# Attention scores by 64-row tiles, and head sums on TensorE

### What does this kernel compute?

```python
qkv = jnp.einsum('bchw,oc->bohw', x, w_qkv)
...
k = jnp.concatenate([kh + rel_h, kw + rel_w], axis=-1).reshape(-1, WIN * WIN, d)
sim = jnp.einsum('bid,bjd->bij', q, k)
attn = jax.nn.softmax(sim, axis=-1)
out = jnp.einsum('bij,bjd->bid', attn, v)
...
x = x + _L0_conv_ref(_gn(x), ...)
```

### What was edited?

- The two parts of keys and queries are stored twice, so that the 32 rows of a head hold its 8 channels times the four pairs of parts. Queries are loaded into a tile that holds zeros where the other head of a pair lies, with the window index innermost; the multiplication by the mask goes.
- A score product uses 64 rows (two heads) instead of 128. Its count stays, 16 per window.
- POOL copies each window's values into a tile of zeros with each head's channels in their own place. PE multiplies each head's probabilities (64 columns) with these and sums the heads in PSUM: 32 matmuls of 64 columns instead of 8 of 256 (the trace records each float32 matmul as two). One addition to x is left on DVE.
- DVE evacuates three of the four transposed tiles, ACT one.

```diff
         k_part = [sb(f"k_part{i}", [P, PROWS, PCOLS], F16) for i in range(2)]
-        q_part = [sb(f"q_part{i}", [P, NWIN, Q64], F16) for i in range(2)]
+        q_part = [sb(f"q_part{i}", [P, NGY, Q64, NROW], F16) for i in range(2)]
         k_pairs = sb("k_pairs", [P, Q, PROWS, PCOLS], F16)
-        q_pairs = sb("q_pairs", [P, Q, NWIN, Q64], F16)
+        q_wide = sb("q_wide", [P, Q, NGY, 2, Q64, NROW], F16)
...
         relhw = sb("relhw", [P, WIN, WIN])
+        rel_high = sb("rel_high", [P, WIN, WIN], F16)
         rel_pairs = sb("rel_pairs", [P, WIN, WIN], F16)
-        half = sb("half", [P, 2])
-        hm = sb("hm", [P, HEADS])
-        hm_wide = sb("hm_wide", [P, 2, HEADS, Q64], F16)
+        half = sb("half", [P, 3])
         inside = sb("inside", [P, 2])
         vrow = [sb(f"vrow{g}", [P, 4, P]) for g in range(NVG)]
-        qw = [sb(f"qw{i}", [P, Q, HEADS, Q64], F16) for i in range(QWRING)]
         vs = [sb(f"vs{i}", [HK, 2, P]) for i in range(VSRING)]
+        vm = [sb(f"vm{i}", [HK, 2, HEADS, P]) for i in range(VMRING)]
         nmx = [sb(f"nmx{i}", [P, Q, 2]) for i in range(2)]
...
-        def mask(eng, ops, w, p):
-
-            if w % NROW == 0:
-                eng.wait_ge(pairs_in[w // NROW], 32 * PAIRS)
-
-            wait(eng, scores_ready, 2 * (w - QWRING) + p + 1)
-            own = slice(2 * p, 2 * p + 2)
-            ops.tensor_tensor(qw[w % QWRING][:, own, :, :], q_pairs[:, own, w, :].unsqueeze(2).broadcast_to([P, 2, HEADS, Q64]),
-                              hm_wide[:, :, :, :], ALU.mult).then_inc(masked[p], 1)
 
...
                 q0, q1 = NROW * Q64 * y, NROW * Q64 * (y + 1)
-                for h in range(2):
-                    sp.wait_ge((k_high, k_rest)[h], k_until[y])
-                    sp.dma_start(k_dram[h, :, k0:k1], flat_k[h][:, k0:k1]).then_inc(k_out[h], 16)
-                for h in range(2):
-                    sp.wait_ge((q_high, q_rest)[h], 2 * y + 2)
-                    sp.dma_start(q_dram[h, :, q0:q1], flat_q[h][:, q0:q1]).then_inc(q_out[h], 16)
-                for h in range(2):
-                    sp.wait_ge(k_out[h], 16 * (y + 1))
-                    for pair in (2 * h, 2 * h + 1):
-                        sp.dma_start(k_pairs[C * pair:C * pair + C, :, :, :].rearrange("p b r c -> p b (r c)")[:, :, k0:k1],
-                                     k_dram[h, :, k0:k1].rearrange("(b c) n -> c b n", b=Q)).then_inc(pairs_in[y], 16)
-                for h in range(2):
-                    sp.wait_ge(q_out[h], 16 * (y + 1))
-                    for pair in (h, h + 2):
-                        sp.dma_start(q_pairs[C * pair:C * pair + C, :, :, :].rearrange("p b x q -> p b (x q)")[:, :, q0:q1],
-                                     q_dram[h, :, q0:q1].rearrange("(b c) n -> c b n", b=Q)).then_inc(pairs_in[y], 16)
+                for part in range(2):
+                    sp.wait_ge((k_high, k_rest)[part], k_until[y])
+                    for copy in range(2):
+                        sp.dma_start(k_dram[:, part, copy, :, k0:k1], flat_k[part][:, k0:k1]).then_inc(k_out, 16)
+                for part in range(2):
+                    sp.wait_ge((q_high, q_rest)[part], 2 * y + 2)
+                    for copy in range(2):
+                        sp.dma_start(q_dram[:, copy, part, :, q0:q1], flat_q[part][:, q0:q1]).then_inc(q_out, 16)
+                sp.wait_ge(k_out, 64 * (y + 1))
+                for head in range(HEADS):
+                    r = 4 * D * head
+                    sp.dma_start(k_pairs[r:r + 4 * D, :, :, :].rearrange("p b r c -> p b (r c)")[:, :, k0:k1],
+                                 k_dram[:, :, :, :, k0:k1].rearrange("(b g) a c d n -> g (a c d) b n", b=Q)[head, :, :, :]).then_inc(pairs_in[y], 16)
+                sp.wait_ge(q_out, 64 * (y + 1))
+                sp.wait_ge(cleared, 1)
+                for head in range(HEADS):
+                    r = 4 * D * head
+                    sp.dma_start(q_wide[r:r + 4 * D, :, y, head % 2, :, :].rearrange("p b q x -> p b (q x)"),
+                                 q_dram[:, :, :, :, q0:q1].rearrange("(b g) a c d n -> g (a c d) b n", b=Q)[head, :, :, :]).then_inc(pairs_in[y], 16)
 
...
+            def split_heads(w):
+
+                pool.wait_ge(v_loaded[w % VSRING], 32 * (w // VSRING + 1))
+                wait(pool, pv_done, w + 1 - VMRING)
+                for c in range(2):
+                    blocks = vm[w % VMRING][:, c, 0, 0:D]
+                    to = bass.AP(blocks.tensor, blocks.offset, [blocks.ap[0], [C, Q], [P + D, HEADS], [1, D]])
+                    mm = nc.gpsimd.tensor_copy(to, vs[w % VSRING][:, c, :].rearrange("p (b g d) -> p b g d", b=Q, g=HEADS))
+                mm.then_inc(by_head, 1)
+
             nc.gpsimd.memset(wbd[:, :, :], 0.0).then_inc(zeros_done, 1)
...
-                    divide(w, 1)
-                if there(w + 4):
-                    mask(pool, nc.gpsimd, w + 4, 1)
+            nc.gpsimd.memset(q_wide[:, :, :, :, :, :].rearrange("p b y e q x -> p (b y e q x)").bitcast(F), 0.0).then_inc(cleared, 1)
+            for i in range(VMRING):
+                nc.gpsimd.memset(vm[i][:, :, :, :], 0.0).then_inc(cleared, 1)
+            pool.wait_ge(cleared, 1 + VMRING)
+            for w in range(NWIN):
+                split_heads(w)
+                divide(w, 0)
+                divide(w, 1)
...
-            def residual(w, h):
+                                      pt[b % 2][0:HK, :].rearrange("p (c j q) -> p c j q", c=2, j=2)).then_inc(pts_dve, 1)
+
+            def residual(w):
 
                 y0, x0 = corner(w)
                 xv = x_sb[:, :].rearrange("p (h w) -> p h w", h=QROWS)[:, y0:y0 + BLK, x0:x0 + BLK]
-                if h:
-                    dve.wait_ge(res_step, HEADS * w + h)
-                else:
-                    dve.wait_ge(pv_done, w + 1)
-                nc.vector.scalar_tensor_tensor(
-                    xv, ov[w % 2][:, Q64 * h:Q64 * h + Q64].rearrange("p (r c) -> p r c", r=BLK),
-                    hm[:, h:h + 1], xv, ALU.mult, ALU.add).then_inc(res_step, 1)
+                dve.wait_ge(pv_done, w + 1)
+                nc.vector.tensor_tensor(xv, xv, ov[w % 2][:, 0:Q64].rearrange("p (r c) -> p r c", r=BLK), ALU.add).then_inc(res_step, 1)
...
                     dve.wait_ge(rel_split, 1)
-                    nc.vector.tensor_tensor(rel_pairs[2 * C:P, :, :], relhw[2 * C:P, :, :], rel_pairs[2 * C:P, :, :], ALU.subtract).then_inc(rel_split, 1)
+                    nc.vector.scalar_tensor_tensor(rel_pairs[:, :, :], relhw[:, :, :], half[:, 2:3], rel_high[:, :, :], ALU.mult, ALU.add).then_inc(rel_split, 1)
                 for h in range(2):
                     rest_queries(2 * y + h)
-            dve.wait_ge(wide_ready, 2)
...
                 if there(w + 2):
                     maxes(w + 2, 0)
-                if there(w - 1):
-                    residual(w - 1, 0)
                 if there(w + 1):
                     inverse(w + 1, 1)
-                if there(w - 1):
-                    residual(w - 1, 1)
                 if there(w):
                     evac(w, 2)
                 if there(w - 1):
-                    residual(w - 1, 2)
+                    residual(w - 1)
+                if there(w):
+                    evac(w, 3)
                 if there(w + 2):
                     maxes(w + 2, 1)
                     inverse(w + 2, 0)
-                if there(w - 1):
-                    residual(w - 1, 3)
-                if there(w + 4):
-                    mask(dve, nc.vector, w + 4, 0)
                 if there(w - 1) and w % NROW == 0:
...
+
+            def exps(w, p, j):
                 s = w % 2
-                if b == 0:
+                if j == 0:
                     act.wait_ge(max_ready, 2 * w + p + 1)
                     wait(act, pt_ready, Q * w + 2 * p + 2 - 2 * Q)
-                for j in range(2):
-                    nc.scalar.activation(probs[s][p][:, b, j, :], sc[p][:, b, NK * j:NK * j + NK], ACT.Exp,
-                                         bias=nmx[s][:, 2 * p + b, j:j + 1], accum_out=sums[s][:, 2 * p + b, j:j + 1]).then_inc(exp_done, 1)
+                for b in range(2):
+                    nc.scalar.activation(probs[s][p][:, j, b, :], sc[p][:, j, NK * b:NK * b + NK], ACT.Exp,
+                                         bias=nmx[s][:, 2 * p + j, b:b + 1], accum_out=sums[s][:, 2 * p + j, b:b + 1]).then_inc(exp_done, 1)
...
-                    evac(w, 3)
                 if there(w + 2):
...
-                pe.wait_ge(masked[p], w + 1)
-                for j in range(2):
-                    for b in range(2):
-                        to, own = sc[p][:, b, NK * j:NK * j + NK], qw[w % QWRING][:, 2 * p + b, 2 * j:2 * j + 2, :].rearrange("p h q -> p (h q)")
-                        nc.tensor.matmul(to, own, k_pairs[:, 2 * p + b, y0:y0 + WIN, x0:x0 + WIN], start=True, stop=False)
-                        mm = nc.tensor.matmul(to, own, rel_pairs[:, :, :], start=False, stop=True)
+
```

(97 more changed lines are left out.)

3 lines of the change are left out of this document (removed).

### What did one profiled run look like?

How to read it: one execution, slowest core, us unless ns; L and a number is a source line. 1 busy time by engine, 2 the same in 40 slices (tenths; PEclk the granted TensorE clock), 3 DMA queues, 4 the chain that set the end, 5 groups by cost and what they waited for, 6 DMA issues and landing times. The chain is left out here.

```text
span 531.8 us, 14377 instructions; the slowest of 8 cores (517.8 to 531.8 us)
## 1 busy us (share of the span) xinstructions
PE 395.2 (74%) x5629; PEld 279.2 (52%) x5629; DVE 349.2 (66%) x763; ACT 286.2 (54%) x894; POOL 209.0 (39%) x171
## 2 busy tenths in 40 slices
PE   0656999999999999528174977995840098669997
PEld 0435777767776777313042544553530098427885
DVE  3636999999999999631264678785730032377875
ACT  0355999989999999414365767752400011234331
POOL 0007888888888887201143266240000020003000
PEclk9996999999999999857668799887975557899999
DMA  4295960000000000087687446635893120014000
GB/s 126 60 189 143 247 169 24 21 25 24 23 21 24 24 25 16 5 210 194 167 210 175 129 132 123 150 112 63 166 199 76 33 70 4 2 48 110 1 17 30
DMA packets 43988, 47.68 MB, mean 90 GB/s; under 512 B 11946, under 2 KB 39655, under 8 KB 43815
## 3 DMA queue, kind: packets, MB, share of 16 engines
q1 hardware_dynamic: 39368, 36.76, 29.2%
q0 software_dynamic: 2752, 8.80, 7.1%
q10 hardware_dynamic: 1794, 1.14, 0.9%
HBM read 31.94 MB, written 12.67 MB: 84 GB/s over the span
## 5 line engine op out<-in xcount | busy, mean ns | idle before, releaser
L440 ACT ACTIVATE at_probs<-at_sc,at_nmx 128x196 f32<-128x196 f32 x288 | 120.8, 431 | 22.3 <-DVE at_nmx L322 22.0
L291 POOL TENSOR_TENSOR at_probs<-at_probs,at_rs 128x784 f32<-128x784 f32 x72 | 113.7, 1579 | 22.1 <-DVE at_rs L327 22.1
L519 PE MATMUL at_pt<-ident,at_probs 128*98 128x128 f32 x576 | 77.8, 278 | 6.4 <-DVE at_pts L332 3.2
L519 PEld LDWEIGHTS at_pt<-ident,at_probs 128*98 128x98 f32 x576 | 60.5, 129 | 28.2 <-issue 24.9
L973 ACT ACTIVATE dn_mix<-dn_mps 128x432 f32<-128x432 f32 x96 | 46.2, 532 | 47.2 <-PE dn_mps L846 47.1
L322 DVE TENSOR_REDUCE at_nmx<-at_sc 128x4 f32<-128x784 f32 x72 | 69.3, 962 | 2.9 <-PE at_sc L507 2.7
L1072 DVE TENSOR_SCALAR dn_mix<-dn_mps 128x432 f32<-128x432 f32 x96 | 53.5, 599 | 24.1 <-PE dn_mps L846 23.9
L506 PE MATMUL at_sc<-at_k_pairs,at_qw 128*128 128x196 f16 x288 | 57.2, 256 | 11.1 <-DVE at_qw L224 8.5
L440 ACT ACTIVATION_READ_ACCUMULATOR at_probs<-at_sc,at_nmx 128x1 f32 x288 | 60.5, 210 | 0.0
L846 PE MATMUL dn_mps<-dn_stack,dn_selw 42*128 42x432 f16 x192 | 33.6, 392 | 36.1 <-DMA dn_stack<-deform_corners 29.0
L224 POOL TENSOR_TENSOR at_qw<-at_q_pairs,at_hm_wide 128x512 f16<-128x512 f16 x36 | 41.7, 1161 | 40.8 <-DMA at_q_pairs<-attention_queries 40.8
(11 more groups left out here) (200 smaller groups left out, 694.2 us busy)
## 6 DMA issues: line engine op xcount, KB each, us to landing
slab<-in_w SPq DMA_DIRECT2D x4, 1024.0 KB, 17.7
slab<-deform_image SPq DMA_DIRECT2D x18, 200.0 KB, 5.7
at_vs<-attention_values SPq DMA_DIRECT2D x72, 49.0 KB
dn_offs<-deform_maps POOLq DMA_DIRECT2D x5, 486.0 KB, 5.0
deform_corners<-dn_split POOLq DMA_DIRECT2D x5, 486.0 KB, 5.7
dn_stack<-deform_corners POOLq DMA_DIRECT2D x10, 243.0 KB, 6.9
at_q_pairs<-attention_queries SPq DMA_DIRECT2D x12, 192.0 KB, 6.5
dn_patch<-deform_pixels SPq DMA_DIRECT2D x6, 384.0 KB
```

The source lines that it names most:

```text
L291: nc.gpsimd.tensor_tensor(probs[s][p][:, :, :, :], probs[s][p][:, :, :, :], rs[s][:, 2 * p:2 * p + 2, :].unsqueeze(3).broadcast_to([P, 2, ...
L440: nc.scalar.activation(probs[s][p][:, b, j, :], sc[p][:, b, NK * j:NK * j + NK], ACT.Exp, bias=nmx[s][:, 2 * p + b, j:j + 1], accum_out=su ...
L519: mm = nc.tensor.transpose(pt[b % 2][0:HK, o:o + P], probs[s][p][:, b % 2, j, HK * c:HK * c + HK], ident)
```

### How long did it take before?

| | |
|---|---|
| median of three timed runs | 539.0 us (535.61 to 540.91) |
| the profiled execution, its own time | 534.05 us |
| its span (slowest core) | 531.8 us |
| busy over the span: PE, DVE, ACT, POOL | 74%, 66%, 54%, 39% |
| the maxima on DVE, line 322 | 72 of 962 ns |
| one half of the query mask on DVE, line 224 | 36 of 689 ns |
| the other half on POOL, line 224 | 36 of 1161 ns |
| the division on POOL, line 291 | 72 of 1579 ns |

### What did the forecast say?

DVE set the old pace, PE close behind; PE's 4.3 us a window was the new one, 0.45 us lower. That saves 16 us over 36 windows, less 3 us at the start: 526 us from 539.0, range 512 to 541.

### What happened to the run time?

The kernel now needs 4.1% more time.

The kernel after the change took 559.43 us (median of four, 558.46 to 562.42) against 537.87 us before (median of four, 535.61 to 540.91): ratio 1.0414, 95% interval 1.0358 to 1.0470. It is 4% slower, where 526 us was predicted.

A forecast was written before the change was run, and what follows sets the result against it.

The forecast's parts named there:

- That the doubled stores cost 3 us, all of it before the first window: Before the first window, where DMA is already busy, storing keys and queries twice was to give back 3 us.
- That the new pace is the busiest engine's time, PE's 4.3 us, 0.45 below the old: In attention, PE's time was to fall from 4.5 to 4.3 us a window and set the pace, 0.45 us lower.
- the 16 us expected: Gain in the attention loop: 0.45 us a window, 16 us over 36 windows.
- That DVE falls to 4.0 us a window: In attention, DVE was to lose three additions and the query mask, gain one evacuation, and fall 0.6 to 0.7 us.
- That 64 short value instructions take 1.3 us: PE's value products, 64 instructions of 64 columns at 20 ns each, were to take 1.3 us a window, from 1.07.
- That two 64-row score tiles overlap, 0.5 us less a window: PE's score products on two 64-row tiles were to overlap and save 0.5 of 1.54 us a window.
- That POOL's clearing fits its early wait: POOL's clearing was to fit into the time it waits early in the kernel.
- The way in which it was to end slower: Value instructions at 35 ns (2.3 us), tiles not overlapping: PE 5.7 us a window, 576 us in all; chance of slower 0.14.

### Why was the prediction wrong?

The kernel was predicted to take 526 us and took 559.4, against 537.9 before. The main cause of the measured outcome is a hole of 19 us in the attention loop, in which PE waits behind POOL for values that are still to be loaded, and not the price of any computing instruction. The change stores keys and queries twice, and it lets POOL spread each window's values ahead of its divisions. SP, which issues the transfers, works through its list in order, so the values of window 4 were issued at 87.1 us instead of 71.2, and they were asked for about 8 us earlier counted from the first scores (24.5 us after them, at 72.1, instead of 32.9, at 75.7). With the first scores 4.7 us late, that makes 15.9 - 4.7 + 8.4 = 19.6 us of hole, added to the start that is late anyway; POOL waited 21.0 us and PE 18.9. With the value loads moved ahead in the queue and nothing else, the kernel took 541.9 us instead of 559.4 (ratio to before 1.0105 instead of 1.0414).

- **That the doubled stores cost 3 us, all of it before the first window.** This is the step that failed. The start is 5.4 us late (mean of the cores), and the larger bill came later, where the prediction put nothing: the queue, and POOL's new copy of the values ahead of its divisions. On the slowest core of the kernel before, PE already waited 0.3 us for these values (0 to 2.9 us over the cores), so there was no reserve. With each part stored once, which makes the scores other ones but leaves the loads as they are, the values were issued 9.3 us earlier and the kernel took 551.3 us; with POOL's spreading moved behind a division and nothing else it took 547.3 us. The slow start is in part open: single stores took back 2.9 of the 5.4 us (mean of the cores), and query casts with a quarter of the length 0.7.
- **That the new pace is the busiest engine's time, PE's 4.3 us, 0.45 below the old.** The second step that failed. PE is busy about that, 36.75 of 40 us or 4.3 us a window, but the window takes 4.68 us: maxima on DVE, exponentials on ACT, then the reciprocal, two evacuations and the next maxima on DVE form a ring without a gap. The evacuation that moved to DVE lies in the ring. On top of the moved value loads, one reciprocal put behind one evacuation brought the window to 4.42 us and the kernel to 535.7 us, and the evacuation put back on ACT brought them to 4.33 us and 531.0 us. The old pace was 4.80 us on the mean, so of the 16 us expected 4.4 came (0.12 us in 36 windows).
- **That DVE falls to 4.0 us a window.** Right: 33.27 of 40 us (34.10 in the next 40) at 4.68 us a window are 3.9 to 4.0 us.
- **That 64 short value instructions take 1.3 us.** Right in kind, a little high: 1.14 us, from 25.0 us for 1408 of them in 22 windows.
- **That two 64-row score tiles overlap, 0.5 us less a window.** Right. The matmuls of half a window took 0.84 us from the first's start to the last's end (120.94 to 121.78 us), and take 0.56 us (121.54 to 122.10 us). The Trainium skill, "TensorE: Matmul & The Clock Gate", Part 3 on packing small matmuls, says that tiles at different row positions run concurrently in one array. The trace agrees: two matmuls of 64 rows start within 5 ns of each other, and the next pair follows after 0.09 us (0.14 us behind the first pair), where a matmul of 128 rows followed the last by 0.09 us before.
- **That POOL's clearing fits its early wait.** Right: it ends at about 12 us, 42.6 us before POOL has anything to copy.
- **The way in which it was to end slower**, short instructions at 35 ns and tiles that don't overlap, was not the way it did: in the steady stretch 64 value instructions take 1.10 us, 17 ns each, and the tiles overlap.

What stays open: with each part stored once, the values of window 4 were still issued 6.7 us later than before, of which 2.6 us came before the first value loads, 1.8 in the second of the three sets of keys and queries and 2.2 in the third. Why was not taken apart further. Which ring sets the 4.42 us that are left with the reciprocal moved was not followed either, and that move was not tried together with the evacuation put back on ACT.

### What carries over to other kernels?

Before a change adds transfers to a queue that issues in order, look for what stands behind them and at how little the first consumer waits for it now: a wait of 0.3 us is no reserve, and work moved ahead of a shared list asks for its data earlier. When several engines are nearly full, the pace after relieving them can be set by a ring through their lists and not by the busiest one; follow one buffer around and add. A piece of work can cost less on the engine that it fills, if there it lies outside that ring.

### What did the runs show of the hardware?

- Writes of float16 to SBUF 24 bytes apart made a 384-element cast on ACT take 2.0 us (mean of six) instead of 0.48 and a subtraction on DVE 1.85 instead of 0.55. With the writes side by side and the reads from PSUM 32 bytes apart they took 478 and 549 ns (medians), as in the kernel before, which reads eight neighbours at a time (478 and 552 ns). The Trainium skill, "SBUF — State Buffer", Door 1 on the port swizzle, says that SBUF has lines of 16 bytes and that accesses which cross to a new line each time pay. The trace agrees for these writes.
- A weight load of 64 by 128 float16 with elements 24 bytes apart took 138 ns for the keys and 156 for the relative terms (medians), where 128 by 128 side by side took 96 and 97; a pair of matmuls still followed the last by 0.09 us. The two differ in rows too, so how much the spacing alone costs is not shown.
- The hole also slows PE behind it: PE was idle from 76.2 to 95.1 us, its granted clock was 0.50 (1.2 of 2.4 GHz) from 84 to 96 us and, with PE busy again, from 96 to 100 us, and the 64 value instructions that start at 97.8 us took 1.93 us instead of the 1.10 at full clock.
